# A graph layer whose sums by node are formed for two chunks of edges at a time

## The chip, the cores and the metric

The kernel runs on one core of one Trainium2 chip. The metric is the time of one execution on the device, in microseconds (us), as the median of several runs; lower is better. Within the core, TensorE (PE) multiplies matrices into PSUM, and its weight loads are listed apart as PEld; VectorE (DVE) and ScalarE (ACT) work element by element; GpSimd (POOL) here issues gathers by index; SyncE (SP) starts transfers.

## The reference

One layer of a graph network over 6250 nodes and 200000 edges, 64 features wide, in float32. Edges are sorted by their end node `dst`.

```python
features = H[id_Xe[0]]                                  # x by src
M_in = jnp.concatenate([features, Xe], axis=1)          # 200000 x 128
Y = jax.nn.relu(M_in @ M_W.T + M_b)                     # a message per edge
Z = jax.ops.segment_sum(Y, id_Xe[1], num_segments=6250) # sums by node
U_in = jnp.concatenate([H, Z], axis=1)
H_next = jax.nn.relu(U_in @ U_W.T + U_b)
out = layernorm(x + H_next)
```

## The kernel before

The half of the message that depends on the source node alone, x times the first half of `M_W`, is computed once for all nodes, stored to memory (`Y_rows`) and kept in SBUF (`Y_parts`, as a high and a low part). The edges are then worked through in 195 full chunks of 1024 (8 tiles of 128) and one short one (chunk 195, 3 tiles).

For a chunk c:

- **Gathered tiles.** POOL gathers 5 to 7 of the 8 tiles' rows from `Y_rows`, one indirect transfer for each tile (line 442), in the order of the chunks; it may be six chunks ahead (`G = 6`) and waits for nothing else. `picked_tiles` and `gathered_tiles` say which: a chunk with c % 7 == 3 has one picked tile, every other has two, and from chunk 20 on every tenth and from chunk 25 on every twelfth has one tile fewer to gather, since SP or ACT load that one row by row.
- **Picked tiles.** The one or two last tiles are not gathered but selected by PE (`pick`, line 1117): DVE builds a one-hot matrix `onehot_src` of the source nodes (`compare_src`, line 832), PE multiplies it with `Y_parts` in 16 products of 384 or 448 columns, DVE masks the result (`mask_pick`, line 792) and sums it (`sum_pick`, line 801). Between the products of a chunk's first pick stand the four transposes of its edge features (line 1059). `p_pick` has two buffers, so a pick waits until DVE has masked the pick before the last.
- **Edge products.** `add_edges` (line 1082) multiplies the transposed edge features with the second half of `M_W` into one of three PSUM banks `p_messages`. Each of the four products is two instructions in the trace. It waits until the sums of chunk c - 3, which stand in the same bank, have been added to the node table.
- **Messages.** DVE adds the gathered rows to the edge products (`add_rows`, line 822), which is the only place that waits for POOL's gathers; ACT applies relu (line 574).
- **Sums by node.** PE multiplies each of the 8 tiles of messages with a one-hot matrix of 72 end nodes (`sum_window`, line 1129; 16 instructions in the trace). Even tiles go to the upper half of the output partitions and odd tiles to the lower, as 128x64 weights. DVE adds the two halves to the node table `XZ` (`start_window` with line 838, `end_window` with line 841).

Engines run their own programs in the order in which they are written; nothing else sets the order. On PE an iteration c is: edge products of c, sums by node of chunk c - 1, picks of c + 1 with the transposes between. On DVE it is: masks of c, the one-hot matrix of end nodes, sums of the picks, first half of the sums by node of c - 1, gathered rows of c, second half, then the layer mask of c + 1 and `compare_src` for chunk c + 2. From chunk 162 on four early parts of the node update (line 1102 on PE, lines 910 to 929 on DVE) are mixed in.

A second branch for inputs whose chunks reach over more than 72 nodes (`all_windows`) exists and is not taken here.

Of the kernel before, what the change touches and what calls it, by code (L numbers as in the profile page):

```python
# [6 lines left out]
def gnn_residual_layernorm_kernel(  # L7
# [25 lines left out]
    NC = NE // CHUNK  # L33
# [61 lines left out]
    def picked_tiles(c):  # L95
        if not X <= c < NC:
            return []
        return [TILES - 1] if c % 7 == 3 else [TILES - 2, TILES - 1]

    def gathered_tiles(c):  # L100
        if c == NC:
            return list(range(TT))
        return [j for j in range(TILES)
                if j not in picked_tiles(c) and not (c in row_chunks + slow_chunks and j == ROWS_TILE)]

    picks = [(c, j) for c in range(NC + 1) for j in picked_tiles(c)]
    picks_of = {c: [k for k, (d, j) in enumerate(picks) if d == c] for c in range(NC + 3)}

    def gathered_by(c):
        return 16 * sum(len(gathered_tiles(d)) for d in range(c % G, c + 1, G))  # L110
# [24 lines left out]
    with ctx:  # L135
# [514 lines left out]
        def _(dve):  # L650
# [121 lines left out]
            def compare(c, start):  # L772
                nodes, tiles = ends_of(c)
                nc.vector.scalar_tensor_tensor(  # L774
                    out=onehot[c % SLOTS][:, 0:tiles, :], in0=count_b[:, 0:tiles, :], scalar=start,
                    in1=nodes.unsqueeze(2).to_broadcast([P, tiles, WIN]),
                    op0=ALU.add, op1=ALU.is_equal).then_inc(s_onehot, 1)

            def layers(c):
                n = len(picks_of[c])  # L780
                nc.vector.tensor_tensor(layer_mask[c % 2][:, 0:n, :],  # L781
                                        src_layer[:, c, CODED - n:CODED].unsqueeze(2).to_broadcast([P, n, LAYERS]),
                                        p_layer.unsqueeze(1).to_broadcast([P, n, LAYERS]),
                                        ALU.is_equal).then_inc(s_layer_mask, 1)

            def mask_pick(k):
                c, j = picks[k]
                t = k - picks_of[c][0]
                if t == 0:
                    dve.wait_ge(s_layer_mask, c - X + 1)  # L790
                dve.wait_ge(s_picked, k + 1)
                nc.vector.tensor_tensor(masked[k % 2][:, :, :],  # L792
                                        p_pick[k % 2][:, 0:LAYERS * D].rearrange("p (b d) -> p d b", d=D),
                                        layer_mask[c % 2][:, t, :].unsqueeze(1).to_broadcast([P, D, LAYERS]),
                                        ALU.mult).then_inc(s_masked, 1)

            def sum_pick(k):
                c, j = picks[k]

                dve.wait_ge(s_masked, k + 1)  # L800
                nc.vector.tensor_reduce(gathered[c % G][:, j * D:(j + 1) * D],  # L801
                                        masked[k % 2][:, :, :], AX.X, ALU.add
                                        ).then_inc(s_pick_summed, 1)
# [33 lines left out]
            def add_even(c, columns):  # L837
                nc.vector.tensor_tensor(columns, columns, p_windows[c % SLOTS][0], ALU.add).then_inc(s_even_added, 1)  # L838

            def add_odd(c, columns):  # L840
                return nc.vector.tensor_tensor(columns, columns, p_windows[c % SLOTS][1], ALU.add)  # L841

            def window_columns(c):
                start = dve.value_load(base_i[0:1, c:c + 1], min_val=0, max_val=N - 1)
                return XZ[D:P, bass.ds(start, WIN)]

            def start_window(c, columns):
                if c > 0:

                    dve.wait_ge(s_chunk_added, c)  # L850
                dve.wait_ge(s_window, c + 1)
                add_even(c, columns)

            def end_window(c, columns):
                dve.wait_ge(s_even_added, c + 1)
                add_odd(c, columns).then_inc(s_chunk_added, 1)

            def add_all_windows(c):
                with dve.Fori(0, NWIN) as w:
                    compare(c, window_start[:, bass.ds(w, 1)])  # L860
                    dve.wait_ge(s_window, c * NWIN + w + 1)
                    columns = XZ[D:P, bass.ds(w * WIN, WIN)]
                    add_even(c, columns)
                    dve.wait_ge(s_even_added, c * NWIN + w + 1)
                    add_odd(c, columns).then_inc(s_window_added, 1)
                dve.wait_ge(s_window_added, (c + 1) * NWIN)
                dve.sem_inc(s_chunk_added, 1)

            def chunks(narrow):
                dve.wait_ge(s_dst_last_loaded, 2 * 16)  # L870
                for c in range(NC + 1):
                    for k in picks_of[c]:
                        mask_pick(k)
                    if narrow:
                        compare(c, base[:, c:c + 1])
                    for k in picks_of[c]:
                        sum_pick(k)
                    if narrow:
                        if c > 0:
                            start_window(c - 1, columns)  # L880
                    elif c > 0:
                        add_all_windows(c - 1)
                    add_rows(c)
                    if narrow and c > 0:
                        end_window(c - 1, columns)
                    if picks_of[c + 1]:
                        layers(c + 1)
                    for k in picks_of[c + 2]:
                        compare_src(c + 2, k)
                    if narrow:  # L890
                        for begun, g in early_chunks.items():
                            if 0 <= c - begun - 1 < EARLY_STEPS:
                                update_early(g, c - begun - 1)

                        columns = window_columns(c)
                if narrow:
                    start_window(NC, columns)
                    end_window(NC, columns)
                else:
                    add_all_windows(NC)  # L900
                    for g in range(EARLY):
                        for step in range(EARLY_STEPS):
                            update_early(g, step)
# [78 lines left out]
        def _(pe):  # L982
# [81 lines left out]
            def transpose_edges(c):  # L1064
                for q in range(PAIRS if c < NC else TQ):
                    transpose_pair(c, q)

            def transpose_x_rows(c):
                pe.wait_ge(s_gathered[c % G], gathered_by(c))
                for q in range(PAIRS):  # L1070
                    last = nc.tensor.transpose(p_x_rows_T[:, q * P:(q + 1) * P], gathered[c % G][:, q * P:(q + 1) * P],
                                               ident[:, :])
                last.then_inc(s_x_rows_T, 1)
# [80 lines left out]
            def chunks(windows):  # L1154
                transpose_edges(0)
                transpose_x_rows(0)
                for c in range(NC + 1):
                    add_edges(c)
                    if c > 0:
                        windows(c - 1)  # L1160
                    if c < NC and not picks_of[c + 1]:
                        transpose_edges(c + 1)
                    if c + 1 < X:
                        transpose_x_rows(c + 1)
                    if windows is one_window and c in early_chunks:
                        pe.wait_ge(s_chunk_added, EARLY_CHUNK)
                    for k in picks_of[c + 1]:
                        pick(k, c + 1 if k == picks_of[c + 1][0] else None,
                             early_chunks[c] if windows is one_window and c in early_chunks
                             and k == picks_of[c + 1][-1] else None)  # L1170

                pe.wait_ge(s_u_parts, 1)
                pe.wait_ge(s_chunk_added, NC - 1)
                pe.wait_ge(s_masked, len(picks))
                pe.wait_ge(s_edges_T_copied, NC + 1)
                start_update(0, 4)
                windows(NC)
                if windows is all_windows:
                    pe.wait_ge(s_chunk_added, NC + 1)
                    for g in range(EARLY):  # L1180
                        for t in range(FB):
                            early_block(g, t)
# [57 lines left out]
```

## Time and profile before

| | us |
|---|---|
| median of 3 runs | 1511.18 (1511.14 to 1511.37) |
| the profiled execution, whole | 1512.44 |
| its span, first to last instruction | 1510.6 |
| PE busy | 1478.2 (98%) |
| PEld busy | 1391.9 (92%) |
| DVE busy | 1243.6 (82%) |
| POOL busy | 1119.1 (74%) |
| ACT busy | 243.9 (16%) |

The chain of work that ended last is PE for 97% of the span; picks on line 1117 are 69% of it, edge products 11%, sums by node 8%, transposes 6%. The mean granted TensorE clock is 0.995 of full speed.

In the rows, times are from the start of the span. An entry with xN is N instructions of one kind merged, its time reaching from the first one's start to the last one's end. In brackets stands the idle time of the engine ahead of it and what ended it. Ends of matmuls are modelled, their starts are not.

### The profile page before, as it was taken

How to read it: one execution, taken by the hardware profiler on the slowest of the kernel's cores; microseconds unless marked ns; L12 is line 12 of the kernel's file. 1: busy time of each engine (PE TensorE's matmuls, PEld its weight loads, DVE VectorE, ACT ScalarE, POOL GpSimd, SP SyncE). 2: the span in 40 equal slices, each digit the busy share in tenths (PEclk: the TensorE clock that was granted, in tenths of full speed). 3: DMA queues.
4: the chain of work that ended last, by engine and by line, in shares of the span. 5: the costliest groups of instructions: out<-in, count | busy, mean ns of one | idle time of the engine just before them, and what ended most of it. 6: DMA issues, size and time to landing. Idle time of an engine off the chain costs nothing.

```text
span 1510.6 us, 42485 instructions
## 1 busy us (share of the span) xinstructions
PE 1478.2 (98%) x11427; PEld 1391.9 (92%) x11427; DVE 1243.6 (82%) x2150; ACT 243.9 (16%) x464; POOL 1119.1 (74%) x1193
## 2 busy tenths in 40 slices
PE   5899999999999999999999999999999999999997
PEld 4799999999999999999999999999999999999996
DVE  6788888888788888878888888888788888889886
ACT  4221111111111111111111111111111111111111
POOL 6777777777777777777777777777777777777772
PEclk9999999999999999999999999999999999999999
DMA  8433333333333333333333333333333333333322
GB/s 184 98 75 81 79 81 79 82 78 80 79 80 80 79 83 79 81 80 86 74 86 79 80 81 79 80 83 77 80 81 83 83 76 80 77 79 79 75 70 47
DMA packets 128198, 123.63 MB, mean 82 GB/s; under 512 B 59066, under 2 KB 83790, under 8 KB 127956
## 3 DMA queue, kind: packets, MB, share of 16 engines
q0 software_dynamic: 37664, 38.63, 14.5%
q1 hardware_dynamic: 57762, 56.79, 13.4%
q10 hardware_dynamic: 32530, 25.46, 7.0%
q8 instruction: 94, 1.54, 0.4%
q14 instruction: 148, 1.21, 0.3%
HBM read 117.36 MB, written 3.40 MB: 80 GB/s over the span
## 4 chain that ended last, share of the span: by engine, by line
PE 97%; DVE 2%; DMA 0%; issue 0%; ACT 0%; SPq 0%; DVEq 0%; POOL 0%
PE p_pick L1117 69%; PE p_messages L1082 11%; PE p_messages L1129 8%; PE p_edges_T L1059 6%; DMA u_stage<-in_L_gnn_U_W_dram 0%; PE p_bc L1102 0%; DVE XZ L759 0%; PE p_messages L1016 0%; PE p_edges_T L1027 0%; PE p_messages L1087 0%; DVE most L689 0%; DVE least L688 0%; DVE Y_parts L746 0%; PE p_bc L1027 0%; PE p_bc L1136 0%
## 5 line engine op out<-in xcount | busy, mean ns | idle before, releaser
L442 POOL DMA_INDIRECT gathered<-Y_rows,src_all x1134 | 1070.3, 944 | 346.0 <-issue 341.1
L1117 PE MATMUL p_pick<-Y_parts,onehot_src 128*128 128x384 f32 (+1 forms) x5648 | 1145.3, 355 | 0.0
L1117 PEld LDWEIGHTS p_pick<-Y_parts,onehot_src 128*128 128x128 f32 x5648 | 938.7, 189 | 51.5
L832 DVE TENSOR_TENSOR onehot_src<-src_spread,p_dve 128x1024 fp32r<-128x1024 int32 x353 | 414.9, 1214 | 0.0
L792 DVE TENSOR_TENSOR masked<-p_pick,layer_mask 128x448 f32<-128x448 f32 x353 | 218.4, 620 | 210.4 <-PE p_pick L1117 205.9
L564 ACT COPY edges_T<-p_edges_T 128x512 f32<-128x512 f32 x196 | 114.9, 586 | 1223.7 <-PE p_edges_T L1059 1098.4
L1059 PE MATMUL p_edges_T<-ident,edges 128*128 128x128 f32 x782 | 210.6, 273 | 2.3 <-issue 2.3
L1082 PE MATMUL p_messages<-w_edges,edges_T 128*128 128x128 f32 x1564 | 207.5, 276 | 1.7 <-ACT edges_T L564 1.7
L1082 PEld LDWEIGHTS p_messages<-w_edges,edges_T 128*128 128x128 f32 x1564 | 202.0, 192 | 3.0 <-issue 1.8
L801 DVE TENSOR_REDUCE gathered<-masked 128x64 f32<-128x448 f32 x353 | 201.3, 608 | 0.0
L774 DVE SCALAR_TENSOR_TENSOR onehot<-p_dve,base,dst_all 128x576 f32<-128x576 f32 x195 | 157.4, 807 | 1.1 <-issue 1.0
L1129 PE MATMUL p_messages<-onehot,messages 128*64 128x72 f32 x3126 | 141.6, 233 | 4.3 <-ACT messages L574 4.2
L822 DVE TENSOR_TENSOR p_messages<-p_messages,gathered 128x512 f32<-128x512 f32 x191 | 133.3, 698 | 6.8 <-issue 0.9
L1129 PEld LDWEIGHTS p_messages<-onehot,messages 128*64 128x64 f32 x3126 | 112.5, 137 | 28.0 <-ACT messages L574 4.7
L574 ACT ACTIVATE messages<-p_messages 128x512 f32<-128x512 f32 x196 | 118.1, 603 | 8.8 <-DVE p_messages L810 5.2
L1059 PEld LDWEIGHTS p_edges_T<-ident,edges 128*128 128x128 f32 x782 | 108.1, 139 | 6.2 <-issue 2.5
L838 DVE TENSOR_TENSOR XZ<-XZ,p_messages 64x72 f32 x196 | 44.2, 226 | 15.1 <-PE p_messages L1129 9.1
L841 DVE TENSOR_TENSOR XZ<-XZ,p_messages 64x72 f32 x196 | 45.7, 233 | 6.1
L442 POOL DMA_INDIRECT gathered<-in_x_dram,src_first x40 | 38.5, 963 | 16.2 <-issue 11.9
L781 DVE TENSOR_TENSOR layer_mask<-src_layer,p_dve 128x14 f32<-128x14 int32 (+1 forms) x190 | 32.1, 169 | 6.0
L472 POOL TENSOR_TENSOR Y<-Y,std 128x512 f32<-128x512 f32 x4 | 4.1, 1042 | 20.4 <-DVE std L962 20.4
L1102 PEld LDWEIGHTS p_bc<-w_update,XZ 128*128 128x128 f32 x64 | 11.4, 188 | 0.9 <-issue 0.9
(134 smaller groups left out, 192.4 us busy)
## 6 DMA issues: line engine op xcount, KB each, us to landing
edges<-in_edge_attr_dram SPq DMA_DIRECT2D x195, 256.0 KB
row_tile<-Y_rows SPq DMA_DIRECT2D x2304, 0.2 KB
slow_tile<-Y_rows ACTq DMA_DIRECT2D x1920, 0.2 KB
src_spread<-codes ACTq DMA_DIRECT2D x163, 128.0 KB
gathered<-Y_rows,src_all POOLq DMA_INDIRECT x1134
src_spread<-codes ACTq DMA_DIRECT2D x27, 64.0 KB
Y_rows<-Y SPq DMA_DIRECT2D x6, 256.0 KB
out_dram<-Y SPq DMA_DIRECT2D x6, 256.0 KB
```

The costliest lines, as they stand in the source:

```text
L442: nc.gpsimd.indirect_dma_start(out=gathered[c % G][0:parts, j * D:(j + 1) * D], out_offset=None, in_=table, in_offset=bass.IndirectOffsetO ...
L564: nc.scalar.copy(edges_T[c % SLOTS][:, 0:pairs * P], p_edges_T[:, 0:pairs * P]).then_inc(s_edges_T_copied, 1)
L574: nc.scalar.activation(messages[c % SLOTS][:, 0:pairs * P], p_messages[c % SLOTS][:, 0:pairs * P], ACT.Relu).then_inc(s_messages, 1)
L774: nc.vector.scalar_tensor_tensor(out=onehot[c % SLOTS][:, 0:tiles, :], in0=count_b[:, 0:tiles, :], scalar=start, in1=nodes.unsqueeze(2).to ...
L792: nc.vector.tensor_tensor(masked[k % 2][:, :, :], p_pick[k % 2][:, 0:LAYERS * D].rearrange("p (b d) -> p d b", d=D), layer_mask[c % 2][:, ...
L801: nc.vector.tensor_reduce(gathered[c % G][:, j * D:(j + 1) * D], masked[k % 2][:, :, :], AX.X, ALU.add).then_inc(s_pick_summed, 1)
L822: nc.vector.tensor_tensor(sums, sums, gathered[c % G][:, 0:cols], ALU.add).then_inc(s_rows_added, 1)
L832: nc.vector.tensor_tensor(onehot_src[k % SRC_SLOTS][:, :, :], sources.unsqueeze(1).to_broadcast([P, CLASSES, P]), p_class_node.unsqueeze(2 ...
L1059: turned = nc.tensor.transpose(p_edges_T[:, q * P:(q + 1) * P], edges[u][:, q * P:(q + 1) * P], ident[:, :])
L1082: last = nc.tensor.matmul(p_messages[u][:, q * P:(q + 1) * P], edges_T[u][:, q * P:(q + 1) * P], w_edges[:, :], start=(q == 0), stop=(c >= ...
L1117: last = nc.tensor.matmul(p_pick[k % 2][:, 0:blocks * D], onehot_src[k % SRC_SLOTS][:, r, :], Y_parts[:, part, r:NW:CLASSES, :], start=(r ...
L1129: last = nc.tensor.matmul(p_windows[u][j % 2], messages[u][:, j * D:(j + 1) * D], onehot[u][:, j, :], start=(j < 2), stop=(j >= tiles - 2))
```

## The change

On DVE and PE the sums by node of a chunk no longer follow in the next chunk's iteration. They are done in the even iterations alone, for the two chunks before: at c = 2, 4, ..., 194 for c - 2 and c - 1. Iteration 195, the short one, does chunk 194, and chunk 195 follows at the end as before. So there are 97 pairs. On PE both runs of products stand behind the edge products of the even chunk. On DVE the first chunk's halves stand where one chunk's stood, the second chunk's first half follows, and its second half comes behind the layer mask. The wide branch keeps its order.

```diff
+    assert NC % 2 == 1
+    window_pairs = {c: (c - 2, c - 1) for c in range(2, NC, 2)}
+    window_pairs[NC] = (NC - 1,)
...
                     if narrow:
-                        if c > 0:
-                            start_window(c - 1, columns)
+                        if c in window_pairs:
+                            start_window(window_pairs[c][0], columns[0])
                     elif c > 0:
                         add_all_windows(c - 1)
                     add_rows(c)
-                    if narrow and c > 0:
-                        end_window(c - 1, columns)
+                    if narrow and c in window_pairs:
+                        end_window(window_pairs[c][0], columns[0])
+                        if len(window_pairs[c]) > 1:
+                            start_window(window_pairs[c][1], columns[1])
                     if picks_of[c + 1]:
                         layers(c + 1)
+                    if narrow and c in window_pairs and len(window_pairs[c]) > 1:
+                        end_window(window_pairs[c][1], columns[1])
...
-                        columns = window_columns(c)
+                        columns = [window_columns(c)] if c % 2 == 0 else columns + [window_columns(c)]
...
-                    if c > 0:
-                        windows(c - 1)
+                    if windows is all_windows:
+                        if c > 0:
+                            windows(c - 1)
+                    elif c in window_pairs:
+                        for d in window_pairs[c]:
+                            windows(d)
```

In the changed kernel all lines below line 104 stand 4 further down on DVE and 8 further down on PE.

On PE before, each chunk's boundary reads like this: the end of the picks, the edge products (`w_edges`), the sums by node (`onehot`), the next picks.

```order
L1117 MATMUL p_pick<-Y_parts,onehot_src 128x448 x2
L1117 MATMUL p_pick<-Y_parts,onehot_src 128x384 x14
L1082 MATMUL p_messages<-w_edges,edges_T 128x128 x4
L1129 MATMUL p_messages<-onehot,messages 64x72 x8
L1117 MATMUL p_pick<-Y_parts,onehot_src 128x448 x2
L1059 MATMUL p_edges_T<-ident,edges 128x128
```

On PE now, the boundary of an even chunk has the two runs in one row:

```order
L1125 MATMUL p_pick<-Y_parts,onehot_src 128x448 x2
L1125 MATMUL p_pick<-Y_parts,onehot_src 128x384 x14
L1090 MATMUL p_messages<-w_edges,edges_T 128x128 x4
L1137 MATMUL p_messages<-onehot,messages 64x72 x16
L1125 MATMUL p_pick<-Y_parts,onehot_src 128x448 x2
```

and on PE now, the boundary of an odd chunk has none:

```order
L1125 MATMUL p_pick<-Y_parts,onehot_src 128x448 x2
L1125 MATMUL p_pick<-Y_parts,onehot_src 128x384 x14
L1090 MATMUL p_messages<-w_edges,edges_T 128x128 x4
L1125 MATMUL p_pick<-Y_parts,onehot_src 128x448 x2
L1067 MATMUL p_edges_T<-ident,edges 128x128
```

No product is added or dropped; between edge products and picks stands a run of 16 in place of 8 in every second boundary.

On DVE before, each iteration is one after this pattern (masks, end-node matrix, pick sums, first half, gathered rows, second half, layer mask, `compare_src`):

```order
L792 TENSOR_TENSOR masked<-p_pick,layer_mask 128x448 x2
L774 SCALAR_TENSOR_TENSOR onehot<-p_dve,base,dst_all 128x576
L801 TENSOR_REDUCE gathered<-masked 128x64 x2
L838 ISA
L838 TENSOR_TENSOR XZ<-XZ,p_messages 64x72
L822 TENSOR_TENSOR p_messages<-p_messages,gathered 128x512
L841 TENSOR_TENSOR XZ<-XZ,p_messages 64x72
L781 TENSOR_TENSOR layer_mask<-src_layer,p_dve 128x14
L832 TENSOR_TENSOR onehot_src<-src_spread,p_dve 128x1024 x2
```

On DVE now, an even iteration:

```order
L796 TENSOR_TENSOR masked<-p_pick,layer_mask 128x448 x2
L778 SCALAR_TENSOR_TENSOR onehot<-p_dve,base,dst_all 128x576
L805 TENSOR_REDUCE gathered<-masked 128x64 x2
L842 ISA
L842 TENSOR_TENSOR XZ<-XZ,p_messages 64x72
L826 TENSOR_TENSOR p_messages<-p_messages,gathered 128x512
L845 TENSOR_TENSOR XZ<-XZ,p_messages 64x72
L842 ISA
L842 TENSOR_TENSOR XZ<-XZ,p_messages 64x72
L785 TENSOR_TENSOR layer_mask<-src_layer,p_dve 128x14
L845 TENSOR_TENSOR XZ<-XZ,p_messages 64x72
L836 TENSOR_TENSOR onehot_src<-src_spread,p_dve 128x1024 x2
```

The second chunk's two halves stand ahead of the two `compare_src`; an odd iteration has none of the four additions.

## Rows read from the trace of the kernel before

**Rows 1.** Busy time by engine in a stretch: us, then busy us (instructions) of each.

```profile
core 0: us, PE busy (x) PEld busy (x) DVE busy (x) ACT busy (x) POOL busy (x), PEclk, DMA share, GB/s
500.00:700.00 200.00, 200.00 (x1552) 188.97 (x1551) 166.25 (x285) 29.57 (x58) 151.02 (x161) 1.00 0.34 81
```

**Rows 2.** Groups of POOL, 500 to 700 us: xcount | busy, mean ns | idle before.

```profile
L442 POOL DMA_INDIRECT gathered<-Y_rows,src_all x161 | 151.9, 944 | 49.1 <-issue 48.2 <-DVE p_messages L822 0.9
```

**Rows 3.** Waits of DVE over the span: us in total, times, longest.

```profile
DVE masked L792 <- PE p_pick L1117: 205.9, 157, 4.3
```

**Rows 4.** Timeline, 700 to 716 us, a chunk's boundary: start us, us, engine, line.

```profile
703.03 1.03 PEld L1082 LDWEIGHTS p_messages<-w_edges,edges_T 128*128 128x128 f32 x8
...
704.19 0.57 PEld L1129 LDWEIGHTS p_messages<-onehot,messages 128*64 128x64 f32 x16
704.19 0.72 PE L1129 MATMUL p_messages<-onehot,messages 128*64 128x72 f32 x16
...
704.84 0.30 PEld L1117 LDWEIGHTS p_pick<-Y_parts,onehot_src 128*128 128x128 f32 x2
...
705.84 0.23 DVE L838 TENSOR_TENSOR XZ<-XZ,p_messages 64x72 f32 x1
...
706.29 0.70 DVE L822 TENSOR_TENSOR p_messages<-p_messages,gathered 128x512 f32<-128x512 f32 x1 [0.23 <-issue]
...
707.02 0.23 DVE L841 TENSOR_TENSOR XZ<-XZ,p_messages 64x72 f32 x1
...
707.38 2.35 DVE L832 TENSOR_TENSOR onehot_src<-src_spread,p_dve 128x1024 fp32r<-128x1024 int32 x2
...
709.64 0.61 DVE L792 TENSOR_TENSOR masked<-p_pick,layer_mask 128x448 f32<-128x448 f32 x1
...
711.07 1.05 PE L1082 MATMUL p_messages<-w_edges,edges_T 128*128 128x128 f32 x8
...
711.27 0.62 DVE L792 TENSOR_TENSOR masked<-p_pick,layer_mask 128x448 f32<-128x448 f32 x1 [1.02 <-PE p_pick L1117]
...
712.71 0.68 PE L1117 MATMUL p_pick<-Y_parts,onehot_src 128*128 128x448 f32 x2
```

**Rows 5.** Single PE instructions of that boundary, from timelines of 0.005 to 0.03 us.

```profile
703.99 0.28 PE L1082 MATMUL p_messages<-w_edges,edges_T 128*128 128x128 f32 x1
...
704.30 0.36 PE L1129 MATMUL p_messages<-onehot,messages 128*64 128x72 f32 x6
...
704.68 0.23 PE L1129 MATMUL p_messages<-onehot,messages 128*64 128x72 f32 x2
...
705.15 0.36 PE L1117 MATMUL p_pick<-Y_parts,onehot_src 128*128 128x448 f32 x1
...
705.82 0.27 PE L1059 MATMUL p_edges_T<-ident,edges 128*128 128x128 f32 x1
...
706.11 0.34 PE L1117 MATMUL p_pick<-Y_parts,onehot_src 128*128 128x384 f32 x1
```

**Rows 6.** Timelines: last gather and row addition of chunks 24, 158 and 195.

```profile
208.02 0.94 POOL L442 DMA_INDIRECT gathered<-Y_rows,src_all  x1 [0.30 <-issue]
...
212.79 0.70 DVE L822 TENSOR_TENSOR p_messages<-p_messages,gathered 128x512 f32<-128x512 f32 x1
...
1204.72 0.94 POOL L442 DMA_INDIRECT gathered<-Y_rows,src_all  x1 [0.30 <-issue]
...
1212.76 0.70 DVE L822 TENSOR_TENSOR p_messages<-p_messages,gathered 128x512 f32<-128x512 f32 x1
...
1475.69 0.90 POOL L442 DMA_INDIRECT gathered<-Y_rows,src_last  x1 [0.30 <-issue]
...
1493.80 0.37 DVE L822 TENSOR_TENSOR p_messages<-p_messages,gathered 128x192 f32<-128x192 f32 x1
```

**Rows 7.** The gathers' DMA queue, 1477.5 to 1478 us: packets, MB, share.

```profile
q0 software_dynamic: 11, 0.00, 2.8%
```

**Rows 8.** All gathers of line 442: duration ns min/median/max, first and last start.

```profile
L442 POOL DMA_INDIRECT gathered<-Y_rows,src_all x1134: 940/944/962, 56.9 to 1471.9; - x189
```

More of the change, by code:

```diff
@@ L893, in chunks @@
                                 update_early(g, c - begun - 1)
-                        columns = window_columns(c)
+                        columns = [window_columns(c)] if c % 2 == 0 else columns + [window_columns(c)]
                 if narrow:
-                    start_window(NC, columns)
-                    end_window(NC, columns)
+                    start_window(NC, columns[1])
+                    end_window(NC, columns[1])
                 else:
```

## Prediction

> **What bounds the kernel now.** I read the busy time by stretch first. In the steady stretch from 500 to 700 us PE is busy for all of the 200 us, its weight loads for 188.97, DVE for 166.25 and POOL for 151.02 [rows 1]. The reader is to see PE without a gap and to take it for the one bound. Next come the groups of POOL in the same stretch: 161 gathers of 944 ns, and ahead of each some 0.30 us idle that ends with "issue", 48.2 us in all [rows 2]. Every gather has that gap, so I count it as part of a gather: 161 x (0.944 + 0.305) = 201 us. POOL too is occupied the whole time, although its busy share reads 75%. So there are two bounds that run at one speed, and a change on PE alone must be held against POOL.
>
> The waits confirm the order of the two: what DVE waits for is PE's picks, 205.9 us in 157 waits [rows 3], and the row addition, the one instruction that waits for gathers, shows no idle time for a landing in the boundary I read, only 0.23 us of "issue" [rows 4]. PE leads, and POOL is just in time. How much in time is read from pairs of rows [rows 6]: the last gather of chunk 24 is issued by 208.96 and its rows are added at 212.79, 3.8 us later; for chunk 158 it is 1205.66 and 1212.76, 7.1 us; for chunk 195, the last, 1476.59 and 1493.80, 17.2 us. (Which gather is a chunk's last follows from counting the gathered tiles.) How long a gather takes to land after its issue I read at the last one: in the half microsecond up to 1478.0 its queue still moves 11 packets [rows 7], and with that it is done, so it lands 0.9 to 1.4 us after 1476.59; I take 1.2.
>
> **The change on PE.** Nothing is computed less. What can go is what a run of sums by node costs beyond its own products, once for each pair. From single starts at one boundary [rows 5]: the last edge product starts at 703.99 and the second pick behind the run at 705.15, 1.16 us. Without a run in between, the nearest rows are a transpose, another 128-column product, and the second pick behind it: 705.82 to 706.11, 0.29 us. The picks there have 384 columns and at the boundary 448, which adds some 0.03: 0.32 us. The run's own pace: its third instruction starts at 704.30 and its last two at 704.68, six steps of two, 0.063 us for each; eight of them are 0.50 us. What is left, 1.16 - 0.32 - 0.50 = 0.34 us, is the cost of going in and out. It can be seen: the weights of the first sum start at 704.19 together with its product and not ahead, though the loads before end at 704.06 [rows 4], so PE changes over with nothing in flight; and one pick later takes 0.31 us from start to start (704.84 to 705.15), as long as a transpose and a pick take together elsewhere.
>
> With two runs in one row, this is paid once in place of twice, if going from one run to the next costs nothing. No row shows that junction. From below, if the second run pays its entrance again (0.20 us from the last edge product to the first sum against 0.11 inside the edge products, and 0.05 more on the first step: 0.14 us), a pair saves 0.20; if every run pays all, it saves nothing. A loss at the junction I exclude, because the second run has shape, weights and operands of the first. I take the nearest row, which is a step inside a run, no extra cost: 0.34 us for each pair, bounds 0 and 0.34. There are 97 pairs, of which the 95 from chunk 6 on stand before picks: 32 us for PE alone.
>
> The row of PE says that no idle time exists, 200.00 of 200 [rows 1]; by it alone there would be nothing to gain from an order of work. The Trainium skill, in Perfetto Trace Analysis, section Identifying the Most-Contended Engine, says that busy time of matmuls is no good measure since pipelined instructions hide in it, and that the busy share of weight loads is the better one. By that measure 11.03 us of these 200 are open, an estimate of about 0.4 us for each of the some 27 chunks there, which is where the 0.34 us fits. And on the junction: the skill's TensorEngine Tiling (Array Packing), section Tiling Modes, says that a change of tiling mode drains the engine and a change of tile alone does not; by it the junction is free and the sum is the 32 us, while a drain at every start of a run would leave none of it.
>
> **The change on DVE.** The same four additions by pair, moved. An even iteration gets two additions of 0.23 us and one more "issue" gap of about 0.23, some 0.7 us; an odd one loses as much. This lies ahead of `compare_src` and so ahead of the next masks. The cover: the first mask of an iteration ends at 710.25 and the pick that waits for it starts at 712.71, 2.4 us later [rows 4]; the second pick's one-hot matrix is ready at 709.73, earlier still. DVE itself idles 1.02 us ahead of the second mask. And PE comes 0.5 us later in the even chunk, since it has two runs. I cost it at nothing; if the cover were gone PE would wait what DVE is late. The new wait of an odd chunk's edge products for the second half of the sums of c - 3 is released in the iteration before, at about 707.25 against 711.07 when they start: 3.8 us.
>
> The tail (chunks 194 and 195 and the update) has the old order, and nothing moves there.
>
> **What is late next: POOL.** Its gathers take 940 to 962 ns through the whole run, whatever DVE and PE do [rows 8], and it waits for a freed buffer nowhere to speak of (0.9 us in 200, [rows 2]). So its last landing stays at about 1477.8 (at the latest 1478.0), and the last row addition, now at 1493.80, can come forward by 15.8 us at most. What lies behind it, some 17 us, stays. So 15.8, not 32, is the ceiling. A little less is reached, because PE must catch up after each point at which POOL holds it. The point that decides is chunk 158: gathers landed at about 1206.9 against the addition at 1212.76, so 5.9 us of lead; behind it 18 pairs follow, 18 x 0.34 = 6.1 us; and DVE may be late against PE by 2.4 us, as above, before PE feels it. Sum 5.9 + 6.1 + 2.4 = 14.4 us. By chunk 24, with 85 pairs behind it, much more would be free. Without the 2.4 it is 12.0, so the bounds are 12.0 and 15.8.
>
> The sum is made against the profiled execution: 1512.44 - 14.4 = 1498.0 us. The median of the runs is 1.26 us lower, so the forecast is 1511.18 - 14.4 = 1496.8 us, with a range of its own of 1495.4 (15.8) to 1499.2 (12.0).
>
> **Rivals.**
>
> 1. A pair saves less than 0.20 us, because the second run pays its entrance and part of its exit. For: no row shows the junction. Against: the cost stands at the change of weight shape, of which a pair has one less. At 0.20, chunk 158 gives 5.9 + 3.6 + 2.4 = 11.9 us, 1499.3. At 0.10, PE itself is the bound: 95 x 0.10 = 9.5 us, 1501.7. At 0.05 it is 1506.4.
>
> 2. No change: every run pays all. For: PE shows no gap. Against: the late weights in [rows 4]. 1511.2 us.
>
> 3. POOL is not a bound, because its 0.30 us gap shrinks when it is asked for more. For: the page calls it idle. Against: it is there in nearly every gather, also where POOL is far from waiting for anything. Then the full 32 us, 1479 us.
>
> 4. Slower: the even iteration of DVE. Its place is the first mask behind `compare_src`, on which the first pick of the next iteration waits. It decides from 2.4 us of delay on, against 0.7 counted, for instance if the additions had to wait for the second run in PSUM or the wait for POOL ahead of them, at the row addition, came on top in every pair. At 0.5 us over, PE waits 0.5 in each pair, 95 x (0.5 - 0.34) = 15 us more, 1526 us. Against: the runs are done before DVE arrives (704.91 against 705.84 for one run [rows 4], and the second ends only half a microsecond later, while its addition comes behind 707).
>
> **How the numbers follow.** POOL as ceiling, 68 in 100; a pair that saves little, 14 (10 of them within 1503); no change, 7; full gain, 4; slower, 7. The range from 1494.5 to 1503 holds the first and most of the second, and leaves about 2 in 10 out. About 0.2%, 3 us, is what a measurement of this kernel can tell from no change: faster by more 0.86, within 0.07, slower 0.07.
>
> **What would show it.** In the changed profile the sums by node come as runs of 32 instructions, with one late weight load ahead, and a run's second half starts 0.06 us behind its first. POOL's last gather still ends near 1476.6 us. DVE's idle time ahead of the row addition, now nearly none, becomes tens of microseconds, ended by gathers, and that ahead of the masks falls. The lead of chunk 195 shrinks from 17.2 us to about 3. PE shows short waits of picks for DVE. If POOL's last gather ends much earlier, or the row addition still never waits, the forecast fails; if runs of 32 show a second late load in the middle, rival 1 or 2 holds.

## The result: half of the gain, and the profile after

The changed kernel takes 1504.03 us (median of 5 runs, 1503.12 to 1504.18) against 1511.18 us (1510.74 to 1511.49) in the same comparison; the ratio is 0.995 with an interval of 0.9937 to 0.9963. So it is faster, by 7.15 us, where 14.4 us and 1496.8 us were forecast, and it lies outside the range of 1494.5 to 1503.0.

The page of the changed kernel has the span, the busy times, and a chain that ended last which no longer is PE's alone:

```profile
span 1501.7 us, 42485 instructions
...
PE 1451.8 (97%) x11427; PEld 1379.3 (92%) x11427; DVE 1235.8 (82%) x2150; ACT 248.1 (17%) x464; POOL 1118.9 (75%) x1193
...
POOL 55%; PE 21%; issue 19%; DVE 3%; DMA 1%; ACTq 0%; DVEq 0%; ACT 0%; POOLq 0%
```

Before, that chain was PE for 97%. Now POOL's gathers and the "issue" gaps between them make three quarters of it; it runs over them until 1104 us, which is chunk 144, and mostly over PE from there on. PE's busy time fell by 26.4 us while the span fell by 8.9: most of what PE saved became waiting.

At a chunk's boundary PE does what the working said. Narrow timelines of PE give, for an even chunk, the last edge product and the picks behind the two runs, and for an odd chunk the last edge product and the second pick:

```profile
713.88 0.28 PE L1090 MATMUL p_messages<-w_edges,edges_T 128*128 128x128 f32 x1
...
714.08 1.22 PE L1137 MATMUL p_messages<-onehot,messages 128*64 128x72 f32 x32
715.23 0.68 PE L1125 MATMUL p_pick<-Y_parts,onehot_src 128*128 128x448 f32 x2
...
706.86 0.28 PE L1090 MATMUL p_messages<-w_edges,edges_T 128*128 128x128 f32 x1
...
707.17 0.37 PE L1125 MATMUL p_pick<-Y_parts,onehot_src 128*128 128x448 f32 x1
```

The two runs last 715.23 - 714.08 = 1.15 us from their first start to the first pick, where one lasted 0.65 [rows 4], so the second run costs 0.50, its own products and nothing for the junction. In the odd chunk the last edge product and the second pick behind it are 0.31 us apart; 0.32 was worked out from a transpose. A pair thus saves 0.34 us on PE, as forecast; that this is paid for the change of weight shape is argued from its place and not shown, since no run changes the shape alone.

The waits over the span show what came in its place. Columns: us in total, times, longest.

```profile
DVE masked L796 <- PE p_pick L1125: 115.2, 101, 4.2
DVE p_messages L826 <- DMA gathered<-Y_rows,src_all: 73.2, 64, 3.0
...
PE p_pick L1125 <- DVE masked L796: 15.1, 17, 2.5
```

DVE's wait for picks fell from 205.9 [rows 3], and its row addition now waits 73.2 us for gathers; before, it waited for none. In the steady stretch from 500 to 700 us POOL's group has the busy and the idle time of [rows 2], and PE's busy time as in [rows 1] is no longer whole:

```profile
L446 POOL DMA_INDIRECT gathered<-Y_rows,src_all x161 | 151.9, 944 | 49.1 <-issue 49.1
...
500.00:700.00 200.00, 196.65 (x1563) 187.28 (x1562) 165.01 (x283) 30.96 (x59) 151.20 (x161) 1.00 0.33 81
```

The last gathers and row additions of chunks 24 and 195 in the changed kernel answer to [rows 6]:

```profile
207.53 0.94 POOL L446 DMA_INDIRECT gathered<-Y_rows,src_all  x1 [0.30 <-issue]
...
210.43 0.70 DVE L826 TENSOR_TENSOR p_messages<-p_messages,gathered 128x512 f32<-128x512 f32 x1 [1.33 <-DMA gathered<-Y_rows,src_all]
...
1475.05 0.91 POOL L446 DMA_INDIRECT gathered<-Y_rows,src_last  x1 [0.30 <-issue]
...
1484.89 0.37 DVE L826 TENSOR_TENSOR p_messages<-p_messages,gathered 128x192 f32<-128x192 f32 x1
```

Chunk 24 is now added 2.0 us after its last gather was issued (3.8 before), with a wait for the landing. Chunk 195, however, is added 8.9 us after its last gather (17.2 before), where about 3 were expected. So POOL is the ceiling in the middle of the run and not at its end, and the question was what ate the gain between.

The place where the chain leaves POOL is the last gather and the row addition of chunk 144:

```profile
1100.43 0.94 POOL L446 DMA_INDIRECT gathered<-Y_rows,src_all  x1 [0.30 <-issue]
...
1104.25 0.70 DVE L826 TENSOR_TENSOR p_messages<-p_messages,gathered 128x512 f32<-128x512 f32 x1 [1.51 <-DMA gathered<-Y_rows,src_all]
```

From the end of the gather's issue to the addition that waited for it pass 2.88 us. Over the run the additions that waited for a gather come 1.5 to 3.1 us after it; the prediction had taken 1.2 us for every landing.

What was lost behind that chunk can be read from the starts of PE's edge products. The first lines are the kernel before at chunks 160, 194 and 195:

```profile
1225.61 1.05 PE L1082 MATMUL p_messages<-w_edges,edges_T 128*128 128x128 f32 x8
...
1488.32 1.05 PE L1082 MATMUL p_messages<-w_edges,edges_T 128*128 128x128 f32 x8
...
1490.94 0.68 PE L1082 MATMUL p_messages<-w_edges,edges_T 128*128 128x128 f32 x4 [0.55 <-ACT edges_T L564]
```

and these the changed one at the same chunks:

```profile
1217.85 1.05 PE L1090 MATMUL p_messages<-w_edges,edges_T 128*128 128x128 f32 x8
...
1478.27 1.05 PE L1090 MATMUL p_messages<-w_edges,edges_T 128*128 128x128 f32 x8
...
1482.18 0.71 PE L1090 MATMUL p_messages<-w_edges,edges_T 128*128 128x128 f32 x4 [1.33 <-DVE XZ L845]
```

At chunk 160 the changed kernel is 7.76 us ahead, at 194 it is 10.05, at 195 it is 8.76. Between 160 and 194 lie 17 pairs, worth 5.8 us, of which 2.3 arrive. And the last edge products lose 1.3 us in one step.

In that stretch PE waits for masks. One of the places is this, in the changed kernel at the second step of an early part (lines 922 and 923, which are 914 and 915 before the change; here DVE's lines moved by 8):

```profile
1256.27 0.68 DVE L922 TENSOR_REDUCE total<-p_bc 128x8 f32<-128x512 f32 x1
1256.52 1.05 PE L1090 MATMUL p_messages<-w_edges,edges_T 128*128 128x128 f32 x8
1256.99 0.17 DVE L923 TENSOR_SCALAR mean<-total 128x8 f32<-128x8 f32 x1
1257.71 1.16 DVE L796 TENSOR_TENSOR masked<-p_pick,layer_mask 128x448 f32<-128x448 f32 x2 [0.55 <-issue]
1258.39 0.67 PE L1125 MATMUL p_pick<-Y_parts,onehot_src 128*128 128x448 f32 x2 [0.81 <-issue]
```

The same place before the change:

```profile
1264.36 0.17 DVE L915 TENSOR_SCALAR mean<-total 128x8 f32<-128x8 f32 x1
1264.45 1.05 PE L1082 MATMUL p_messages<-w_edges,edges_T 128*128 128x128 f32 x8
1265.08 1.16 DVE L792 TENSOR_TENSOR masked<-p_pick,layer_mask 128x448 f32<-128x448 f32 x2 [0.55 <-issue]
...
1265.43 0.72 PE L1129 MATMUL p_messages<-onehot,messages 128*64 128x72 f32 x16
1266.09 0.68 PE L1117 MATMUL p_pick<-Y_parts,onehot_src 128*128 128x448 f32 x2
```

Before, the first mask ends at about 1265.70 and the pick that needs it starts at 1266.09: 0.4 us of cover. It existed because the run of sums by node stood between edge products and pick. This is an odd chunk (165), so that run is gone, PE is there 0.84 us earlier (0.50 + 0.34), and it waits. DVE is late as well: line 923 starts 0.47 us behind the edge products, where line 915 started 0.09 us ahead of them. So 0.56 us more are lost; the two further additions of the even iteration (0.7 us) stand ahead of it. Together 0.84 + 0.56 - 0.4 = 1.0 us. In the starts of PE there are four such places behind chunk 160, at the odd chunks 165, 173, 179 and 187: there the first pick starts 1.05, 0.60, 1.20 and 0.59 us later behind the edge products than in other odd chunks, 3.4 us in all.

The theory to test was then: the pairs save 0.34 us each; POOL holds the kernel up to about chunk 160; behind it 3.4 us are lost to masks behind the steps of the early update, and about 0.8 at the last edge products. The rival: the pairs themselves make DVE late, and PE would wait whether gathers are late or not.

### The profile page after: what moved, and what is told of

Its sections match the earlier page's. It is cut to its first block, busy times and chain, and to the rows that moved or that the text cites. A ratio compares the mean times of both kernels' runs of the same rounds, so it can differ in the third digit from the quotient of the medians.

```text
span 1501.7 us, 42485 instructions
## 1 busy us (share of the span) xinstructions
PE 1451.8 (97%) x11427; PEld 1379.3 (92%) x11427; DVE 1235.8 (82%) x2150; ACT 248.1 (17%) x464; POOL 1118.9 (75%) x1193
## 4 chain that ended last, share of the span: by engine, by line
POOL 55%; PE 21%; issue 19%; DVE 3%; DMA 1%; ACTq 0%; DVEq 0%; ACT 0%; POOLq 0%
POOL gathered L446 55%; PE p_pick L1125 15%; PE p_messages L1090 2%; PE p_messages L1137 2%; PE p_edges_T L1067 1%; DVE onehot_src L836 1%; DVE masked L796 0%; PE p_bc L1110 0%; DVE gathered L805 0%; DMA src_first<-in_src_dram 0%; ACTq L599 0%; DVE onehot L778 0%; DMA gathered<-Y_rows,src_all 0%; PE p_bc L1144 0%; DVEq L848 0%
## 5 line engine op out<-in xcount | busy, mean ns | idle before, releaser
L796 DVE TENSOR_TENSOR masked<-p_pick,layer_mask 128x448 f32<-128x448 f32 x353 | 214.4, 620 | 118.9 <-PE p_pick L1125 115.2
L826 DVE TENSOR_TENSOR p_messages<-p_messages,gathered 128x512 f32<-128x512 f32 x191 | 133.3, 698 | 84.3 <-DMA gathered<-Y_rows,src_all 73.2
L1137 PE MATMUL p_messages<-onehot,messages 128*64 128x72 f32 x3126 | 119.7, 230 | 0.0
L1137 PEld LDWEIGHTS p_messages<-onehot,messages 128*64 128x64 f32 x3126 | 105.0, 137 | 11.9 <-issue 0.2
```

What stands on the lines that cost most here:

```text
L796: nc.vector.tensor_tensor(masked[k % 2][:, :, :], p_pick[k % 2][:, 0:LAYERS * D].rearrange("p (b d) -> p d b", d=D), layer_mask[c % 2][:, ...
L826: nc.vector.tensor_tensor(sums, sums, gathered[c % G][:, 0:cols], ALU.add).then_inc(s_rows_added, 1)
L1137: last = nc.tensor.matmul(p_windows[u][j % 2], messages[u][:, j * D:(j + 1) * D], onehot[u][:, j, :], start=(j < 2), stop=(j >= tiles - 2))
```

## Experiments

### Is POOL a bound, before and after?

The same 63 gathers are left out of the kernel before and of the changed one. Tile 0 of every third chunk keeps old rows, so those messages are not the reference's; PE and DVE do the same work.

```diff
         return [j for j in range(TILES)
-                if j not in picked_tiles(c) and not (c in row_chunks + slow_chunks and j == ROWS_TILE)]
+                if j not in picked_tiles(c) and not (c in row_chunks + slow_chunks and j == ROWS_TILE)
+                and not (j == 0 and c > X and c % 3 == 0)]
```

For the kernel before:

> The kernel before, with tile 0 of every third chunk from chunk 6 on not gathered (63 of 1177 gathers left out, so those messages are wrong): POOL has 63 x 1.25 = 79 us less to do, PE exactly the same. Theory (PE alone bounds the kernel before, POOL only follows): no change, 1510 to 1512 us, PE's edge products at the same times. Rival (gathers already bound the kernel before, hidden by modelled ends of matmuls): clearly faster, 1500 us or less.

Measured: 1511.02 us, ratio 0.9996 (0.9987 to 1.0005). No change. The kernel before was PE's alone; POOL only kept step with it.

For the changed kernel:

> The changed kernel with the same 63 gathers left out. Theory (the changed kernel is held back by gathers until about chunk 160; without them every pair keeps its 0.34 us): 95 x 0.34 = 32 us less, plus what two pairs before chunk 6 give, less 1.3 us that the short chunk's edge products wait at the end and 3 us of waits for masks at the early update: 1480 to 1485 us; waits of row additions for gathers near nothing. Rival (the pairs make DVE late, and PE waits for masks whether gathers are late or not): the waits of picks for masks stay and the time stays above 1497 us.

Measured: 1486.11 us (1483.76 to 1488.37), ratio 0.9825 (0.981 to 0.984). The rival falls: without the late gathers the pairs give 25 us. The median lies 1 us above the expected stretch. Its waits, over the span:

```profile
PE p_pick L1126 <- DVE masked L797: 2.4, 4, 0.9
```

The row addition's wait for gathers is gone, and of PE's waits for masks four are left, 2.4 us. They stand behind chunk 160, at the same four steps. At the first:

```profile
1241.12 0.68 DVE L923 TENSOR_REDUCE total<-p_bc 128x8 f32<-128x512 f32 x1
...
1242.56 1.16 DVE L797 TENSOR_TENSOR masked<-p_pick,layer_mask 128x448 f32<-128x448 f32 x2 [0.56 <-issue]
1243.24 0.67 PE L1126 MATMUL p_pick<-Y_parts,onehot_src 128*128 128x448 f32 x2 [0.81 <-DVE masked L797]
```

By the starts of PE the four places cost 3.4 us here too. So these waits don't come from gathers.

### Are the four waits those of the early update?

The steps on DVE are moved from the end of an iteration, where the next masks stand behind them, to behind the masks.

```diff
                     for k in picks_of[c]:
                         mask_pick(k)
                     if narrow:
+                        for begun, g in early_chunks.items():
+                            if 0 <= c - begun - 1 < EARLY_STEPS:
+                                update_early(g, c - begun - 1)
                         compare(c, base[:, c:c + 1])
...
                     if narrow:
-                        for begun, g in early_chunks.items():
-                            if 0 <= c - begun - 1 < EARLY_STEPS:
-                                update_early(g, c - begun - 1)
-
```

> The changed kernel with the steps of the early update on DVE (24 steps from chunk 163 on) moved from the end of an iteration, ahead of the masks of the next, to behind the masks of the same iteration index, ahead of the one-hot matrix of end nodes. Theory (four of the pairs' gains were eaten because such a step makes the masks late and PE's next pick waits 0.6 to 1.2 us, 3.4 us in four places behind chunk 160): those waits go, 2 to 3.5 us faster than the changed kernel, 1500.5 to 1502 us. Rival (the waits are late gathers, handed on through DVE): the waits stay or move, within 0.7 us of 1504.0.

Measured: 1501.19 us (1500.88 to 1501.95), 2.84 us below the changed kernel; ratio to the kernel before 0.993 (0.9916 to 0.9943). The theory holds in the main. Of PE's idle time between 1225 and 1478 us one wait for a mask is left:

```profile
PE p_pick L1124 <- DVE masked L796: 0.2, 1, 0.2
```

The same place as above now has the masks ahead of the early step (line 926), and the pick waits 0.20 us for its mask:

```profile
1257.91 1.15 DVE L796 TENSOR_TENSOR masked<-p_pick,layer_mask 128x448 f32<-128x448 f32 x2
1258.58 0.67 PE L1124 MATMUL p_pick<-Y_parts,onehot_src 128*128 128x448 f32 x2 [0.20 <-DVE masked L796]
1258.98 0.69 DVE L926 TENSOR_TENSOR p_bc<-p_bc,mean 128x512 f32<-128x512 f32 x1
```

By the starts of PE 1.05 of the 3.4 us are left, at four odd chunks with early steps, so 2.4 us are won there. The other 0.4 of the 2.84 us lie inside the spread of either kernel's runs (1.1 us).

### The two together: what the pairs are worth

The steps moved and the 63 gathers left out, both edits as above.

> The changed kernel with the steps of the early update behind the masks and with the 63 gathers left out (tile 0 of every third chunk from chunk 6 on, so those messages are wrong): neither of the two things that took the pairs' gain back. Theory: the waits for masks behind chunk 160 were 3.4 us and go here too, 2.5 to 3.4 us faster than with the gathers alone left out, 1482.7 to 1483.6 us at its median, with the same spread from the start phase; 97 pairs at 0.34 us less the 1.3 us at the end would be 31.5 us below the kernel before, 1480 us. Rival: a further wait takes the place of the one removed, 1486 us.

Measured: 1482.29 us (1482.09 to 1482.82), ratio 0.9809 (0.9796 to 0.9822), 0.4 us under the expected stretch and 29.3 us below the kernel before. Its edge products of chunk 194:

```profile
1456.97 1.05 PE L1090 MATMUL p_messages<-w_edges,edges_T 128*128 128x128 f32 x8
```

1488.32 - 1456.97 = 31.35 us ahead of the kernel before, where 32 were worked out for PE alone. But this execution was 2.27 us ahead at the edge products of chunk 8 already, and there the start phase plays in: the kernel before with fewer gathers, which has no pairs, is 0.87 us ahead of the same trace. From chunk 8 on 29.1 us arrive of the 31.6 that 93 pairs are worth. With both hindrances gone, the pairs give nine tenths of what the boundary promised; the other 2.5 us are the 1.05 us left at the early steps and small losses that were not followed up.

### The wait of the last edge products

In the changed kernel chunk 195's edge products wait for the addition of chunk 192, which the pair moved into iteration 194. Here the last pair is undone; `columns` is kept by chunk to that end.

```diff
-    window_pairs = {c: (c - 2, c - 1) for c in range(2, NC, 2)}
-    window_pairs[NC] = (NC - 1,)
+    window_pairs = {c: (c - 2, c - 1) for c in range(2, NC - 2, 2)}
+    window_pairs.update({c: (c - 1,) for c in range(NC - 2, NC + 1)})
```

> The changed kernel with chunks 192 and 193 not taken as a pair in iteration 194, but each in the iteration behind it as before the change. Theory (the short chunk's edge products wait 1.3 us for the sums of chunk 192, whose addition the pair moved behind the picks of 194): the 1.3 us go and one pair's 0.34 us come back, so 0.9 to 1.0 us faster than the changed kernel, 1503.1 us, and the 1.33 us idle time of PE ahead of the last edge products is gone. Rival (that wait lies beside something else that ends as late, such as the last picks' masks): no change, 1504.0 us.

Measured: 1503.78 us (1503.28 to 1504.23), 0.25 us below the changed kernel, inside the spread of either. Its wait there:

```profile
1481.96 0.57 PE L1092 MATMUL p_messages<-w_edges,edges_T 128*128 128x128 f32 x3 [0.55 <-ACT edges_T L568]
```

The wait for the addition is gone, but 0.55 us for ACT's copy stand in its place, as they did before the change. So the pair costs 1.33 - 0.55 = 0.78 us there and not 1.33, and giving up its 0.34 leaves 0.44 to win, which the medians do not tell from nothing. The traces show it: at the edge products of chunk 192 this execution is 0.21 us behind the changed kernel's (1463.09 against 1462.88), at those of chunk 195 it is 0.22 ahead (1481.96 against 1482.18), 0.43 us won.

### A version for the two ceilings

If POOL holds the kernel up to chunk 160 and PE behind it, tiles can be moved: fewer gathers and more picks ahead of it, the reverse behind. On top of the moved steps:

```diff
-        return [TILES - 1] if c % 7 == 3 else [TILES - 2, TILES - 1]
+        single = c % 8 == 3 if c < 160 else c % 7 == 3 or c in (181, 188)
+        return [TILES - 1] if single else [TILES - 2, TILES - 1]
```

> The changed kernel with the steps of the early update behind the masks, and with tiles moved between PE and POOL: before chunk 160, where gathers come last, one picked tile in place of two in every eighth chunk and not in every seventh (3 picks more for PE, 3 gathers fewer for POOL); behind it two more chunks with one pick (181 and 188; 2 picks fewer, 2 gathers more). Theory (POOL bounds up to chunk 160, PE behind it): 3 x 1.25 = 3.7 us earlier at chunk 160, and 2 x 2.8 = 5.6 us less on PE behind it, so 7 to 9 us faster than with the steps moved alone: 1492 to 1495 us. Rival (PE and DVE, not gathers, hold the kernel before chunk 160): 3 x 2.8 = 8.4 us more there against 5.6 less behind, so 1503 us or more.

Measured: 1499.0 us (1498.46 to 1499.09), ratio 0.9917 (0.9904 to 0.9931). Faster than with the steps alone, but by 2.2 us where 7 to 9 were expected. The sum had left out what the prediction itself had said: this kernel has only one gather less in all, so the last one ends where it did before. Its last gather and row addition:

```profile
1475.47 0.90 POOL L447 DMA_INDIRECT gathered<-Y_rows,src_last  x1 [0.30 <-issue]
...
1479.21 0.37 DVE L827 TENSOR_TENSOR p_messages<-p_messages,gathered 128x192 f32<-128x192 f32 x1
```

The addition comes 14.6 us earlier than in [rows 6], out of the 15.8 that the last landing allows. POOL is now the ceiling to the end: its gathers and their gaps make 93% of the chain that ended last.

The same tiles moved in the kernel before, and nothing else:

> The kernel before with the same tiles moved between PE and POOL and nothing else. Theory (it is bound by PE, of which one pick more is asked in sum): one pick of 2.8 us, 1514 us. Rival (the shares were badly set before too, and moving them gains by itself what it gains with the pairs): 1504 us or less.

Measured: 1514.2 us, ratio 1.002 (1.0011 to 1.0029). The shares are no gain by themselves; only with the pairs has PE time for more picks.

Then four gathers fewer and four picks more in all:

```diff
-        return [TILES - 1] if c % 7 == 3 else [TILES - 2, TILES - 1]
+        single = c % 9 == 3 if c < 160 else c % 7 == 3 or c == 181
+        return [TILES - 1] if single else [TILES - 2, TILES - 1]
```

> As the kernel with moved shares and moved steps, but with four picks more than before the change in all: one picked tile in every ninth chunk before chunk 160, and behind it in chunks 164, 171, 178, 181, 185 and 192. So 4 gathers fewer than before (1173) and 4 picks more. Theory (what is left is the sum over the run: POOL's last gather ends 4 x 1.25 = 5 us earlier and lets the last row addition come forward by up to 20.8 us; PE with the waits gone gained 30 us with fewer gathers, less 4 x 2.8 = 11 us for the picks, so 19 us): 16 to 18.5 us below the kernel before, 1493 to 1495.5 us. Rival (with the two so close, each waits for the other at places and neither ceiling is reached; the pick's 2.8 us come on top): 1499 us or more.

Measured: 1495.78 us (1495.38 to 1495.95), ratio 0.9895 (0.9879 to 0.9912): 15.4 us below the kernel before, 8.25 below the changed one, and 0.3 above the expected stretch. Waits for gathers and for masks are both small:

```profile
DVE p_messages L827 <- DMA gathered<-Y_rows,src_all: 11.9, 16, 1.7
...
PE p_pick L1125 <- DVE masked L797: 1.0, 3, 0.7
```

## Why the prediction was wrong, step by step

- **The saving of a pair** (0.34 us, junction free): right. The boundary shows it, and with gathers and early steps out of the way 29.1 us arrive of the 31.6 that the pairs from chunk 8 on are worth. So rivals 1 and 2 fall. The rule of the Trainium skill in TensorEngine Tiling (Array Packing), section Tiling Modes, by which the junction is free, agrees with the 0.50 us of the second run. The rule of the Trainium skill in Perfetto Trace Analysis, section Identifying the Most-Contended Engine, that the busy share of matmuls is no good measure, agrees too: PE read 200.00 of 200 us in [rows 1] and there were 0.34 us a pair to save all the same.
- **POOL as the ceiling in the steady stretch**: right. The row addition waits 73.2 us for gathers, POOL's group did not change by a tenth of a microsecond, and leaving gathers out is worth 18 us in the changed kernel and nothing in the one before. Rival 3 falls.
- **The lead at chunk 158** (5.9 + 2.4 = 8.3 us): the number is nearly right, and in part by luck. At chunk 158 the edge products are 7.5 us ahead and at 160 7.76. But the landing, a term of it, was mis-sized: it was read once, at the last gather, as 1.2 us, and took 2.88 at chunk 144. That chunk and not 158 set the lead, 5.9 us at chunk 146, to which the pairs up to 158 add. POOL's gathers were on their side about 0.6 us earlier than in the execution that was read (the last one ends at 1475.96 against 1476.59), at the same rate, which gave some of it back. And 0.4 us between chunks 156 and 158 are lost in the kernels with fewer gathers too, so they are not POOL's.
- **The cover of DVE** (2.4 us, "I cost it at nothing"): this is the step that failed most. The 2.4 us were read at one boundary at 710 us and used for the whole run. Behind chunk 160 the steps of the early update stand ahead of the masks, and there the cover was 0.4 us in places. The change also took from it: in an odd chunk the run that PE used to do before its first pick is gone, 0.84 us, and DVE comes 0.56 us later behind its longer even iteration. The working had only looked at the even chunk, where PE comes 0.5 us later. Rival 4 had this place and this wait, and the longer even iteration as one cause, but expected it at every pair, where it came at four odd chunks behind steps of the early update. It cost 3.4 us by the trace, and moving the steps gave 2.4 of them back there, 2.84 by the medians.
- **"The tail has the old order, and nothing moves there"**: wrong. The last pair is chunk 192 and 193, and chunk 195's edge products wait for the addition of 192. It cost 0.78 us by the trace, and undoing that pair won 0.43 there.
- **Placing of the sum**: the lead was taken at a row addition of an even chunk, ahead of two runs of which one is additional, 0.5 us. Together with 0.8 at chunk 158, 3.4 and 0.8 this makes 5.5 of the 14.4, and leaves 8.9, which is the difference of the two spans.
- **From the trace to the runs**: 8.9 us lie between the two profiled executions (1512.44 and 1503.55), 7.15 between the medians. The execution before was 1.26 us above its median and the one after 0.48 below. The 1.26 had been carried over as if such a distance stayed. In the kernel before with fewer gathers, whose PE work is the same, the edge products of chunk 194 start at 1487.44, 0.88 us earlier than in the trace that I read; so a lead over POOL read in one execution can be partly that execution's own. How these 1.7 us arise is not settled by the runs.

## What to carry to other kernels

When two engines run at one speed, a saving on one is worth only the lead that the other has at its tightest point, and it is worth checking by leaving some of the other's work out. A cover is to be read in every stage with its own work and at every boundary that the change makes shorter, not once in the steady one: here the work that was bundled had itself been the cover of a wait. And the saving that was stuck became useful when it was spent on moving work from the engine that had become the bound.

## What the runs showed that was not expected

A gather's 0.30 us "issue" gap did not shrink when POOL became the bound: 161 gathers took 151.9 + 49.1 us in 200 us before and after. So the page's 75% of busy time was an engine that could not do more.

The start phase differs from execution to execution by enough to matter here. With fewer gathers the changed kernel's runs lay from 1483.76 to 1488.37 us, four times as far apart as those of the changed kernel itself. At the edge products of chunk 8 the profiled execution of that kernel was 3.7 us behind that of the same kernel with the early steps moved, so the 3.8 us between their medians are not the steps' alone; behind chunk 162 the traces give the steps 2.4. Which step of the start does it stays open.
